# Group norm apply shared by two engines, relus in equal halves and later roots of a fused attention and MLP layer

### Which function is being tuned?

```python
mod = (_silu(L0_c) @ L0_wmod).reshape(L0_c.shape[0], 6, 1, -1)
sa, ca, ga, sb, cb, gb = (mod[:, 0], ..., mod[:, 5])
ga = (2 * (ga >= 0) - 1) * jnp.maximum(jnp.abs(ga), 0.25)
gb = (2 * (gb >= 0) - 1) * jnp.maximum(jnp.abs(gb), 0.25)
h = _layernorm(x) * (1 + ca) + sa
# attention: q, k, v = h @ W.T in 16 heads of 64; attn = (q k^T) * decay / sqrt(64), causal;
# y = attn v; group norm of y per head over (64, 2048); then @ W_o.T
x = x + ga * _L0_attn_ref(h, ...)
h = _layernorm(x) * (1 + cb) + sb
# ffn
s = h @ Win + bin_                                   # 64 features
hid = relu(s[..., None] * W1 + b1)                   # 64 x 16
g = einsum('btmh,mh->btm', hid, W2) + b2
x = x + gb * (g @ Wout + bout)
```

### What does the change do?

The group norm apply of group 0 is shared: the even pieces stay on VectorE, the odd ones go to ScalarE with a semaphore of their own, and TensorE waits for the one or the other. GpSimd starts behind piece 6. The relus of a pair, three and five before, are four and four, and in even chunks the first four stand ahead of the root of that chunk in ScalarE's program. From chunk 5 on VectorE takes the reciprocal and the bias of a chunk in the same chunk, right behind its statistics (before: up to chunk 6 behind the residual add of the next chunk). In the tail sum 9 goes ahead of the last relus of chunk 14.

```diff
@@ VectorE
-            for j in range(8):
+            for j in range(0, 8, 2):
                 a = yj(j, 0, 4)
                 done(v.tensor_scalar(a, a, ga8[:, j:j + 1], gb8[:, j:j + 1],
                                      ALU.mult, ALU.add), ("yn", 0, j))
@@
                 done(v.tensor_add(xr(t), ps[:], xr(t)), ("x2", t))
-                if 1 <= t <= 7:
+                if 1 <= t <= 5:
                     ln_scale(15 + t)
                 settle()
                 ln_stats(16 + t, xr(t))
@@
                 if 7 <= t < 15:
                     out_add(t - 7)
-                if t >= 7:
+                if t >= 5:
                     ln_scale(16 + t)
             out_add(8)
+            out_add(9)
             relu_last(14)
-            out_add(9)
             relu_last(15)
@@ ScalarE
+            sc.wait_ge(S["d_seq"], vm["gb8"])
+            for j in range(1, 8, 2):
+                a = yj(j, 0, 4)
+                sc.activation(a, a, AF.Identity, bias=gb8[:, j:j + 1],
+                              scale=ga8[:, j:j + 1]).then_inc(S["a_yn"], 1)
@@
             for t in range(NCH - 1):
                 if t >= 5 and t % 2 == 1:
-                    relu((t - 5) // 2, 3, 8)
+                    relu((t - 5) // 2, 4, 8)
                 if t >= 6 and t % 2 == 0:
                     ffn_g((t - 6) // 2)
+                if t >= 4 and t % 2 == 0:
+                    relu((t - 4) // 2, 0, 4)
                 ln_sd(16 + t)
-                if t >= 4 and t % 2 == 0:
-                    relu((t - 4) // 2, 0, 3)
                 ln2_apply(t)
-            relu(5, 3, 8)
+            relu(5, 4, 8)
             ln_sd(31)
@@ GpSimd
-            g.wait_ge(S["d_seq"], vm[("yn", 0, 7)])
+            g.wait_ge(S["d_seq"], vm[("yn", 0, 6)])
@@ TensorE, out_proj
                 for j in range(8):
-                    if tt == 0:
+                    if tt == 0 and j % 2:
+                        t.wait_ge(S["a_yn"], (j + 1) // 2)
+                    elif tt == 0:
                         t.wait_ge(S["d_seq"], vm[("yn", 0, j)])
```

More of the change, by code:

```diff
@@ L241, in build_nc @@
            "t_A", "t_s", "t_g", "t_o", "t_h2",
-           "a_sil", "a_tab", "a_sd", "a_hn", "a_hT", "a_kT", "a_v", "a_y", "a_P", "a_gn", "a_r", "a_g", "a_h2", "p_yn", "t_Y15"]
+           "a_sil", "a_tab", "a_sd", "a_hn", "a_hT", "a_kT", "a_v", "a_y", "a_P", "a_gn", "a_r", "a_g", "a_h2", "p_yn", "a_yn", "t_Y15"]
     )
```

### What did one profiled run look like?

The page is one execution under the profiler, slowest core; times in us unless marked ns, Lnnn a source line. Parts: engine busy times, 40 slices in busy tenths (PEclk is TensorE's granted clock), DMA queues, the critical chain, the costliest instruction groups (busy, mean ns, idle before and its releaser), DMA issues.

```text
span 391.5 us, 7615 instructions; the slowest of 8 cores (388.1 to 391.5 us)
## 1 busy us (share of the span) xinstructions
PE 320.4 (82%) x2713; PEld 169.6 (43%) x2754; DVE 241.0 (62%) x510; ACT 160.7 (41%) x240; POOL 43.3 (11%) x72
## 2 busy tenths in 40 slices
PE   0042765899999999999999999999779878999672
PEld 0041323345555545555545545555434444555340
DVE  0152473556657577646583453997689838887595
ACT  1178037006734206734102344334303566676750
POOL 4026000000000000000020001020259300000000
PEclk9999999799999999999999999999999989999776
DMA  7999999999956592000029600990431422599818
GB/s 157 207 192 170 226 220 200 202 199 172 209 151 110 84 141 60 3 2 2 2 49 162 223 2 2 155 253 28 98 116 28 81 55 50 160 265 254 215 54 321
DMA packets 29140, 51.64 MB, mean 132 GB/s; under 512 B 19311, under 2 KB 19567, under 8 KB 26928
## 3 DMA queue, kind: packets, MB, share of 16 engines
q0 software_dynamic: 8080, 29.76, 41.2%
q1 hardware_dynamic: 20448, 19.95, 18.6%
q10 hardware_dynamic: 576, 1.45, 1.3%
HBM read 60.20 MB, written 8.39 MB: 175 GB/s over the span
## 4 chain that ended last, share of the span: by engine, by line
PE 61%; DVE 14%; DMA 11%; issue 6%; ACT 5%; SPq 0%; POOL 0%; DVEq 0%; ACTq 0%; POOLq 0%
PE ps_a L821 27%; PE ps_a L812 13%; DMA ybf<-wm 9%; PE ps_b L840 3%; PE ps_b L953 3%; PE psY L888 2%; PE psY L879 2%; ACT qf L607 2%; DVE lst L263 2%; DMA xa<-x 2%; PE psM L789 2%; DVE lst L264 2%; PE psM L979 1%; PE psKV L967 1%; DVE qf L480 1%
## 5 line engine op out<-in xcount | busy, mean ns | idle before, releaser
L812 PE MATMUL ps_a<-hT,wq_sb 128*128 128x512 bf16 x247 | 59.4, 396 | 5.5 <-DVE hT L288 3.2
L381 DVE TENSOR_TENSOR st<-ps_b,kb_sb 128x512 bf16<-128x512 f32 x64 | 41.2, 685 | 31.3 <-PE ps_b L840 31.3
L821 PE MATMUL ps_a<-wv_sb,hT 128*128 128x512 bf16 x240 | 57.7, 380 | 2.1 <-issue 1.9
L821 PE MATMUL ps_a<-wk_sb,hT 128*128 128x512 bf16 x249 | 57.3, 379 | 1.5 <-DVE kt L370 0.8
L361 DVE SCALAR_TENSOR_TENSOR qf<-ps_a,kf_sb,tabq 128x512 bf16<-128x512 f32 x32 | 24.0, 751 | 28.1 <-PE ps_a L812 28.1
L812 PEld LDWEIGHTS ps_a<-hT,wq_sb 128*128 128x128 bf16 x256 | 25.1, 100 | 36.2 <-issue 10.7
L519 ACT ACTIVATE sd<-mv,epst 128x1 f32<-128x1 f32 x32 | 9.5, 296 | 73.0 <-DVE mv L266 61.2
L566 ACT CAST vt<-ps_a 128x512 bf16<-128x512 f32 x32 | 18.7, 585 | 46.1 <-PE ps_a L821 46.1
L821 PEld LDWEIGHTS ps_a<-wk_sb,hT 128*128 128x128 bf16 x256 | 24.3, 98 | 28.7 <-issue 1.9
L370 DVE TENSOR_TENSOR kt<-ps_a,kf_sb 128x512 bf16<-128x512 f32 x32 | 22.0, 686 | 20.1 <-PE ps_a L821 20.0
L821 PEld LDWEIGHTS ps_a<-wv_sb,hT 128*128 128x128 bf16 x256 | 22.6, 98 | 26.1
(11 more groups left out here) (145 smaller groups left out, 412.0 us busy)
## 6 DMA issues: line engine op xcount, KB each, us to landing
ybf<-wm POOLq DMA_DIRECT2D x10, 1024.0 KB, 21.7
xa<-x SPq DMA_DIRECT2D x14, 512.0 KB, 13.2
xa<-x POOLq DMA_DIRECT2D x8, 512.0 KB, 22.6
out<-xa SPq DMA_DIRECT2D x8, 512.0 KB, 3.6
wq_sb<-wq POOLq DMA_DIRECT2D x8, 256.0 KB, 33.2
wk_sb<-wk POOLq DMA_DIRECT2D x2, 1024.0 KB, 38.4
wv_sb<-wv POOLq DMA_DIRECT2D x2, 1024.0 KB, 52.7
wq_sb<-wo POOLq DMA_DIRECT2D x1, 2048.0 KB, 16.9
```

The lines of the kernel that those rows point to most:

```text
L381: done(v.tensor_mul(st[c % 2][:, 1024 * gg + 512 * rnd:1024 * gg + 512 * (rnd + 1)], ps_b[:, 512 * gg:512 * (gg + 1)], mask), ("S", c, rnd))
L812: mm = t.matmul(ps, wq[:, 1024 * h + 128 * dc:1024 * h + 128 * (dc + 1)], hT[c % 3][:, 512 * dc:512 * (dc + 1)], start=(dc == 0), stop=(dc ...
L821: mm = t.matmul(ps, hT[c // 4 % 3][:, 512 * dc + 128 * i:512 * dc + 128 * (i + 1)], w[:, 4096 * h + 512 * dc:4096 * h + 512 * (dc + 1)], s ...
```

### How long did it take before?

| | us |
|---|---|
| median of 3 runs | 396.87 |
| the profiled execution, its own time | 393.04 |
| its span | 391.5 |
| TensorE busy | 320.4 (82%) |
| VectorE busy | 241.0 (62%) |
| ScalarE busy | 160.7 (41%) |
| GpSimd busy | 43.3 (11%) |

### What did the forecast say?

VectorE was taken to set the pace up to chunk 5, TensorE to run nearly without gaps later until about 344. Gains 1.3 + 1.7 + 0.47 + 0.8 = 4.3 us, some perhaps lost, gave 393.0 us, range 391.3 to 396.3.

### Faster or slower?

The edit saved 1.6% of the run time.

The changed kernel took 390.07 us (median of 4 runs, 389.73 to 390.31), the kernel before 396.65 us beside it; the ratio is 0.9836 with a 95% interval of 0.9817 to 0.9855. That is 6.6 us faster, 1.6%.

A forecast was written before the change was run, and what follows sets the result against it.

The forecast's parts named there:

- TensorE's wait of 2.35 us stays, with its slow matmuls: At chunk 5 (315.90): early relus now precede chunk 4's root, so the 2.35 us wait was to remain.
- Applies shared between VectorE and ScalarE: Start of the part behind the last projection: four applies on ScalarE give VectorE about 1.3 us back, which survive.
- Relus in equal halves and roots used in the same chunk: Two chunks after chunk 5: pair 1's second relus end near 325.6, not 328.25; TensorE's 1.69 us wait goes, 1.7 stay.
- the early relus cost what the shorter second half returns: At chunk 5: four early relus before chunk 4's root cost about what the second part, four for five, returns.
- one relu less: Tail: the second part of pair 5's relus is one shorter, directly on the chain, worth 0.47 us.
- the moved sum 9: Tail: sum 9 fits VectorE's 3.1 us idle before chunk 14's last relu; up to 1.22 us, counted as 0.8.
- Steady part: After pair 1's removed wait: TensorE runs nearly without gaps until about 344, so the 1.7 us gained there stay.
- The way to 398.5 us: From chunk 5: VectorE waits 0.6 us for roots in ten chunks, TensorE starves, gain gone; over 2% slower given 0.02.

### Why the forecast had the direction and missed the size

**The main cause.** TensorE's granted clock used to fall from 2.4 to 1.2 GHz behind two of its waits, those for the relus of pair 0 and of pair 5 (a pair is two chunks that go through the small MLP together). The change shortens both waits. In its profiled execution the clock no longer fell at pair 5 in any core, and at pair 0 in none of the four undisturbed ones; four other cores have a stall, told further down, and are called stalled. Before, TensorE waited 2.35 to 2.38 us at pair 0 and 2.21 us or more at pair 5; on core 1 the clock was 0.99 during the first wait and 0.50 during the matmuls right behind it. The two groups of eight small matmuls behind each wait took 3.1 to 3.8 us together. With the change an undisturbed core waits 1.71 to 1.74 us at pair 0, and most cores 1.7 to 1.8 us at pair 5; the groups take 1.03 and 1.05 us. When these two waits were partly filled by matmuls of no use in the kernel before, and nothing else was changed, its undisturbed cores became 3.4 us faster (99.2 to 95.8 us from the first apply to the last sum), 1.7 us at either place, and the whole kernel 2.1 us (395.01 for 397.07 us).

**The step that failed.** The forecast counted the shorter waits and held that at pair 0 TensorE's wait of 2.35 us stays, with its slow matmuls. The wait became 0.65 us shorter in undisturbed cores and the matmuls fast: that put a term of 1.7 us at nothing. In the tail it counted no clock at all, where the clock returned 1.7 us as well. For the time of the kernel the second omission is the one that shows. The slowest core of the profiled execution is a stalled one, in which the wait at pair 0 grew to 3.96 us and its matmuls stayed slow; that core has the clock's gain at pair 5 only.

Point by point, by undisturbed cores:

- **Applies shared between VectorE and ScalarE, forecast 1.3 us: right, and it does more.** The first residual add came 6.2 us behind the first apply for 7.5. ScalarE took 2.93 us for its four applies (forecast 2.8), and TensorE's first output projection took 3.61 us as before. A further 0.4 us came up to chunk 4; it goes again when the applies go back, and its cause is open. With all eight applies on VectorE again the changed kernel took 392.7 us, 2.0 us more than with the share by the ratios, give or take 1.1: the wait at pair 0 grew back to about 2.07 us in four of six undisturbed cores, and in three of them the clock fell. So the share helps to keep the clock.
- **Relus in equal halves and roots used in the same chunk, forecast 1.7 us: the wait right, the stage twice as large.** TensorE's wait of 1.69 us before the matmuls on the relus of pair 1 went, as forecast. The stage from the residual add of chunk 4 to that of chunk 8 shrank by 3.4 us (22.3 to 18.9) in undisturbed cores, the other 1.7 being the clock at pair 0: filling that wait alone gave 1.7. In the stalled cores, where the clock still fell, the stage took 20.5 us, which is the forecast gain. That the early relus cost what the shorter second half returns, so that the wait at pair 0 stays, was wrong by some 0.3 us: with the relus and the roots changed and nothing else, that wait was 2.06 to 2.10 us for 2.35 to 2.38.
- **Tail, forecast 0.47 us for one relu less and 0.8 us for the moved sum 9: 2.5 measured, in stalled cores too.** From the residual add of chunk 15 to the last sum 20.7 us became 18.1. Filling the wait of pair 5 alone gave 1.7 there, which is the clock. Sum 9 gave 0.5 us, not 0.8: with it behind the relus of chunk 14 again undisturbed cores took 92.0 us for 91.5. The sum takes 1.2 us and was to fit into a gap of VectorE before these relus. The forecast read 3.1 us for the gap, from the slowest core; the other seven had 2.0 to 2.3. With the wait of pair 5 filled and the clock kept it was 0.5 to 0.6 us, so most of the sum no longer fitted. What the one relu less gave by itself was not measured.
- **Steady part, forecast without loss: right.** From chunk 8 to 15 the cores took 34.6 us for 34.8. The way to 398.5 us, in which VectorE waits for a root that stands behind four relus and TensorE starves, was not taken.

The sum over an undisturbed core is 7.8 us (99.2 to 91.5), and the kernel gained 6.6. The slowest core sets the time, and in the changed kernel it is a stalled one: a one-column operation of VectorE lasted 2.96 us, until GpSimd's applies were done, in four of eight cores. Such a core took 95.4 us, 3.9 more than an undisturbed one: 2.3 for the stall and 1.6 because the clock fell at pair 0. The profiled execution of the kernel before has no stall, but it was 3.6 us faster than that kernel's median. The kernel before with the two waits filled, in which VectorE and GpSimd have the same work as before, has the stall in three cores, where it adds the same 2.3 us. From this a stalled core of the kernel before is estimated at 99.2 + 2.3 = 101.5 us. There the clock falls at pair 0 anyhow, so the stall costs it less. Stalled core against stalled core that makes 6.1 us, near the 6.6 measured; it is an estimate, since no trace shows such a core. With GpSimd's last applies cut short in both kernels no core stalled, and they stood 6.0 to 6.4 us apart, give or take 1.8.

What stays open is what decides whether the clock falls. With only the relus and roots changed, it fell on one core after a wait of 1.72 us and held on another after 1.93, with the same program. Longer waits can pass too: it held after 2.44 us at pair 5 on one core of the changed kernel, and after 2.83 us at pair 0 on one core of the kernel with the filled waits, where two others lost it after 2.84.

### What carries over to other kernels?

Where the profile shows a wait of TensorE with slow matmuls behind it, price both: here shortening a wait by 0.4 to 0.7 us returned 1.7 us more by the clock, in the cores where it held. Test it by filling the wait with useless matmuls; that takes nothing away, and what the kernel gains is the clock's share. And in a program for eight cores compare stages core by core, as the one core that a profile shows can lack what sets the time.

### What did the runs show of the hardware?

- In the kernel before, a wait of 2.2 us or more at pair 5 and of 2.35 us or more at pair 0 was followed by matmuls at 1.2 GHz in all eight cores. The clock was still 0.99 in the wait and 0.50 behind it (core 1). With six matmuls put into each wait and 0.8 to 1.0 us left idle, the clock held in every undisturbed core. Between waits of 1.7 and 2.8 us both outcomes occur in the other runs.
- A VectorE operation with one column took 0.16 us with GpSimd quiet, 0.69 us with GpSimd's 512-column applies running, and 2.93 to 2.97 us in some cores, where it ended together with GpSimd's last apply. The Trainium skill, page "SBUF — State Buffer", section "SBUF: two separate sides", says that VectorE (also with two SBUF inputs) and GpSimd take a shared port pair as an exclusive lock and that the loser waits for the whole instruction. The 0.69 us agree with one apply of 0.76 us (seven of them took 5.30 us on core 6 of the changed kernel); 2.96 us are longer than one instruction, so here the wait was for several applies in a row, and the measurement decides. With GpSimd's work ended before that operation it took 0.16 us in all cores.
